# A graph convolution with mixture-of-experts attention on one core: another counting schedule, tiles aggregated in pairs, and the first head's weights loaded at once

## The chip, the cores and the metric

The kernel runs on one NeuronCore of a Trainium2 chip. The figure is the device time of one execution in microseconds, as a median over runs. The engines are TensorE (PE), VectorE (DVE), ScalarE (ACT), GpSimd (POOL) and SyncE (SP, which here only issues DMAs). Each works through its own list in order and waits on semaphores for the others.

## What is computed

Cut to what matters here; N = 1250 nodes, D = 1024, 40,000 edges, which come sorted by `dst`.

```python
ei = [edge_index, self loops]; row, col = ei
h = layernorm(x) @ W.T + b
deg = count(row) ** -0.5
x = x + segment_sum(deg[row] * deg[col] * h[col], row)
s = layernorm(x)                      # B = 1, S = 1250
# 16 heads, P = 64, 8 experts of which 2 are chosen per token and head
gv, go = top2 gates: sigmoid(s @ Wsel_v), sigmoid(s @ Wsel_o)
q, k = rope(s @ Wq), rope(s @ Wk);  v = sum_e gv_e * (s @ Wv_e)
o = softmax(q k^T / 8) v
s = ln(s + sum_h,e go_e * (o @ Wo_e)); s = ln(s + relu(s W1 + b1) W2 + b2)
return x + s
```

## The kernel before, in words

All matrices are split into a high and a low fp16 part (`_hi`, `_lo`), and a product is three matmuls: high by high, high by low, low by high. Nodes lie in NT = 10 tiles of T = 125.

**Counting.** The sum over edges is done as a dense product with the 1250 x 1250 count matrix. It is built in ten blocks `b`, one per 125 nodes, each cut into VB = 5 windows of 25 nodes. Edges lie in chunks of 125. For a chunk and a window VectorE makes two one-hot matrices (`one_hot`: `hot_src` L917 and `hot_key` L919, a pair), and TensorE multiplies them into the window's sum in PSUM (`count`, L1582). The pairs go through a ring of RING = 10 slots. Ahead of the blocks a plan is computed from the edges: where each window starts and how many rounds of the loop a block needs. The engines read it into registers (`rounds_of` two loads, `firsts_of` five). A block has SLOTS = 4 fixed pairs per window and then rounds of 4 more per window; with this input every block has one round, 40 pairs in all.

Between the pairs TensorE turns the block's tile of normalised x (`turn_tile`, L1573) and does `transform` (L1592 bias, L1598) of the tile before: h = x W.T, 48 matmuls in parts of 12 behind windows 1, 2 and 3 and behind the loop. ScalarE's order in a block is: statistics of the next tile, high part of the turned tile, `keep_raw` (copies h out of PSUM, L1269), `a_high` of the block before (L1302), `take_sums` (L1296, window sums out of PSUM). The sums go to DRAM and back in another shape (SP), get the self loop (`add_self`, L930) and are split (`a_high` on ScalarE, `a_low` on VectorE, L935). POOL splits the eight slabs of the weights W in blocks 0 and 1 (`split_transform`, L693, L697, L699) and normalises each tile (L742). After the last block TensorE sums the degrees (L1646, L1647).

**Aggregation.** Once h is scaled and split (VectorE L1007), TensorE goes through tiles `t` one by one: `aggregate(t)` is 40 matmuls over all blocks (L1665), `aggregate_low` two more here; between them stand the turned normalised tile `t-1` and its gate `logits` (24 matmuls, L1690). VectorE adds the input (`xb`, L1051), ScalarE takes statistics (L1350, L1353, L1356), VectorE normalises, takes low parts and chooses the two best experts; ScalarE's exponential is L1364.

**Head 0.** Each head needs eight chunks of projection weights (`wqkv`) and four of output weights, through two slots of `stage`: load, scaled high part and scaled copy on ScalarE (L1336, L1338 for head 0), low part on POOL (L787), and only then the next load. Before head 0 the output gates of all tiles are turned by TensorE (L1715), copied by VectorE (L1075) and written to DRAM (`goT_dram`), from where ScalarE's queue loads them spread (`load_gates`, L1395). The heads' work is ordered on each engine by a list written out by hand (`tensor_order`, `vector_order`, `scalar_order`), the same for all heads; head 0 has no `output` of a head before.

## Time and profile before

| | us |
|---|---|
| median of 3 runs | 3087.05 |
| lowest, highest | 3083.89, 3087.12 |
| profiled execution, its time | 3082.53 |
| its span, first to last instruction | 3080.7 |
| first one-hot of block 0, of block 1 | 30.64, 77.00 |
| end of the last block's loop | 343.19 |
| first projection of head 0 | 553.70 |

Times in the rows are microseconds from the span's start, unless marked ns. "[x <- E]" behind a row is how long the engine stood idle ahead of it, and what ended this.

### The profile page before, as it was taken

What the parts mean: (1) busy time and instruction counts of PE and PEld (TensorE: products, weight loads), DVE (VectorE), ACT (ScalarE), POOL (GpSimd) and SP (SyncE); (2) the same over time, 40 slices, a digit from 0 to 9 for tenths busy, and PEclk for the clock granted to TensorE, in tenths of its full rate; (3) what the DMA queues carried; (4) which work ended last, traced back from release to release, by engine and by line L of the source; (5) the groups of instructions that cost most, each with busy time, mean ns of one, the idle gap of its engine ahead of it and who ended that gap; (6) DMA issues with size and microseconds to landing.
All of it is one profiled execution on the core that took longest, in us unless ns stands there. A gap on an engine that the chain in (4) does not pass through costs nothing.

```text
span 3080.7 us, 53806 instructions
## 1 busy us (share of the span) xinstructions
PE 2866.2 (93%) x20209; PEld 1617.2 (52%) x20209; DVE 2001.9 (65%) x4490; ACT 1313.1 (43%) x2591; POOL 476.8 (15%) x334
## 2 busy tenths in 40 slices
PE   2878797799999999999999999999999999999988
PEld 1333354455555555555555556565655555555544
DVE  7656567475748575757666666757575757575875
ACT  1121244262626353535344444535353626262463
POOL 6000101220202020111111111111010202020430
PEclk9877799899999999999999999999999999999999
DMA  3211122521203030202020212121111212020344
GB/s 99 76 55 57 48 67 73 122 71 26 76 21 87 16 89 15 82 19 78 23 74 26 71 30 67 42 55 46 51 54 43 62 35 69 28 75 21 101 93 116
DMA packets 94387, 181.66 MB, mean 59 GB/s; under 512 B 8450, under 2 KB 56118, under 8 KB 94012
## 3 DMA queue, kind: packets, MB, share of 16 engines
q1 hardware_dynamic: 46170, 120.87, 13.1%
q10 hardware_dynamic: 43794, 41.93, 5.6%
q0 software_dynamic: 4176, 15.49, 2.4%
q8 instruction: 165, 2.70, 0.4%
q14 instruction: 82, 0.67, 0.1%
HBM read 160.98 MB, written 22.40 MB: 60 GB/s over the span
## 4 chain that ended last, share of the span: by engine, by line
PE 77%; DVE 15%; ACT 3%; issue 3%; DVEq 1%; DMA 1%; POOL 0%; SPq 0%; ACTq 0%; POOLq 0%
PE ps L1767 24%; PE ps L1734 24%; PE ps L1752 7%; PE ps L1598 4%; PE ps L1831 4%; PE ps L1796 2%; PE ps L1815 2%; PE ps L1816 2%; DVE pT L1145 2%; PE ps L1908 2%; DVE mx L1138 1%; PE ps L1886 1%; DVE h_lo L919 1%; DVE og L1171 1%; DVE vt L1128 1%
## 5 line engine op out<-in xcount | busy, mean ns | idle before, releaser
L1767 PE MATMUL ps<-wqkv_hi,xT_hi 128*128 128x512 f16 x1280 | 486.1, 380 | 3.2 <-DVE v L1117 3.2
L1734 PE MATMUL ps<-wo_hi,og_hi 128*128 128x512 f16 x1280 | 485.2, 379 | 2.9 <-DVE arena L1220 1.5
L1767 PE MATMUL ps<-wqkv_lo,xT_hi 128*128 128x512 f16 x1280 | 485.8, 379 | 0.0
L1767 PE MATMUL ps<-wqkv_hi,xT_lo 128*128 128x512 f16 x1280 | 485.6, 379 | 0.0
L1734 PE MATMUL ps<-wo_hi,og_lo 128*128 128x512 f16 x1280 | 485.0, 379 | 0.0
L1734 PE MATMUL ps<-wo_lo,og_hi 128*128 128x512 f16 x1280 | 484.9, 379 | 0.0
L1440 ACT ACTIVATE p<-ps,consts 125x500 f32<-125x500 f32 x400 | 269.2, 673 | 257.6 <-PE ps L1816 159.4
L769 POOL TENSOR_TENSOR wo_lo<-stage,wo_hi 128x1024 f16<-128x1024 f32 x64 | 150.7, 2355 | 1335.5 <-ACT stage L1475 1335.5
L1145 DVE TENSOR_TENSOR pT<-p,pT 125x500 f16<-125x500 f32 x400 | 299.0, 763 | 78.4 <-ACT pT L1442 78.4
L1151 DVE SCALAR_TENSOR_TENSOR arena<-ps,arena 125x512 f32<-125x512 f32 x312 | 214.3, 687 | 98.1 <-PE ps L1734 96.6
L1442 ACT ACTIVATE pT<-ps,consts 125x500 f16<-125x500 f32 x400 | 270.3, 676 | 0.0
L762 POOL TENSOR_TENSOR wqkv_lo<-stage,wqkv_hi 128x640 f16<-128x640 f32 x120 | 168.7, 1406 | 647.8 <-ACT stage L1463 647.8
L1138 DVE TENSOR_REDUCE mx<-ps 125x1 f32<-125x1000 f32 x160 | 190.7, 1192 | 106.4 <-PE ps L1796 106.2
L1752 PE MATMUL ps<-wqkv_hi,xT_hi 128*128 128x128 f16 x1280 | 223.0, 220 | 3.0 <-POOL tok L792 3.0
L1752 PE MATMUL ps<-wqkv_hi,xT_lo 128*128 128x128 f16 x1280 | 222.8, 219 | 0.0
L1752 PE MATMUL ps<-wqkv_lo,xT_hi 128*128 128x128 f16 x1280 | 222.7, 219 | 0.0
L1767 PEld LDWEIGHTS ps<-wqkv_hi,xT_lo 128*128 128x128 f16 x1280 | 125.3, 98 | 151.7 <-issue 0.8
L1734 PEld LDWEIGHTS ps<-wo_hi,og_lo 128*128 128x128 f16 x1280 | 124.7, 97 | 151.8 <-issue 0.3
L1767 PEld LDWEIGHTS ps<-wqkv_hi,xT_hi 128*128 128x128 f16 x1280 | 125.2, 98 | 142.2 <-DVE v L1117 7.7
L1815 PE MATMUL ps<-qkT 128*128 128x250 f16 x800 | 194.0, 273 | 3.5 <-ACT pT L1442 3.1
L1767 PEld LDWEIGHTS ps<-wqkv_lo,xT_hi 128*128 128x128 f16 x1280 | 125.4, 98 | 132.7 <-issue 0.6
L1816 PE MATMUL ps<-qb,kb 65*128 65x250 f16 x800 | 194.5, 273 | 0.0
(274 smaller groups left out, 5030.8 us busy)
## 6 DMA issues: line engine op xcount, KB each, us to landing
stage<-wqkv SPq DMA_DIRECT2D x128, 320.0 KB, 2.9
go_b<-goT_dram ACTq DMA_DIRECT2D x160, 250.0 KB, 4.2
stage<-wo SPq DMA_DIRECT2D x64, 512.0 KB, 3.9
xb<-x SPq DMA_DIRECT2D x20, 448.0 KB
a_dram<-h_hi SPq DMA_DIRECT2D x10, 560.0 KB
h_lo<-a_dram SPq DMA_DIRECT2D x10, 560.0 KB
x_dram<-xb SPq DMA_DIRECT2D x10, 500.0 KB
x_dram<-rowvecs POOLq DMA_DIRECT2D x10, 500.0 KB, 21.1
```

Source lines behind the costliest of these rows:

```text
L762: pool.tensor_tensor(wqkv_lo[:, c, :], stage[:, c % 2, 0:WQKV], wqkv_hi[:, c, :], ALU.subtract)\
L769: pool.tensor_tensor(wo_lo[:, c - KD, :], stage[:, c % 2, :], wo_hi[:, c - KD, :], ALU.subtract)\
L1138: chain.done(dve.tensor_reduce(mx[:, 0:1], ps[0:T, 0:2, 0:4 * T], mybir.AxisListType.XY, ALU.max))
L1145: dve.tensor_tensor(pT_lo[:, j % 2, 2 * u:2 * u + 2, :, 0:T], p_block(j, u), pT_hi[:, j % 2, 2 * u:2 * u + 2, :, 0:T], ALU.subtract).then_ ...
L1151: dve.scalar_tensor_tensor(into, ps[0:T, 6 + n % 2, :], 1.0 / (SQ * SW), into, ALU.mult, ALU.add)\
L1440: act.activation(p32[:, n % 2, :], scores, ACT.Exp, bias=consts[0:T, C_LNP:C_LNP + 1], scale=1.0 / (SQ * SQ * P ** 0.5))
L1442: act.activation(pT_hi[:, j % 2, 2 * u:2 * u + 2, :, 0:T], scores.rearrange("p (t s c) -> p t s c", t=2, s=CH), ACT.Exp, bias=consts[0:T, ...
L1734: last = pe.matmul(ps[:, 6 + half, :], o_part_[:, j % 2, k, a, :], w_part[:, k, half * HALF:(half + 1) * HALF], start=(k == 0 and o_part_ ...
L1752: last = pe.matmul(ps[:, 2 + i % 2, 0:2 * P], x_part[:, k, i, :], w_part[:, k, 0:2 * P], start=(k == 0 and x_part is xT_hi and w_part is w ...
L1767: last = pe.matmul(ps[:, values_bank(i), :], x_part[:, k, i, :], w_part[:, k, 2 * P:WQKV], start=(k == 0 and x_part is xT_hi and w_part is ...
L1815: pe.matmul(into, qkT[:, 1, 2 * u + a, :], qkT[:, 0, CH * j:CH * (j + 1), 0:T], start=True, stop=False)
L1816: last = pe.matmul(into, kb[:, 2 * u + a, :], qb[:, CH * j:CH * (j + 1), 0:T], start=False, stop=True)
```

## The change

It does five things. The counting's fixed part has LEAD = 6 pairs per window and a round STEP = 2 (the ring stays at ten), and the transform goes out in single steps of 6 matmuls behind pairs 2, 7, 11, 15, 19 and 23, the last two steps behind the loop. A tile is turned at the end of the block before, `take_sums` stands ahead of the raw copies on ScalarE, `a_low` of block b-2 stands behind pair 12, and degrees are summed block by block. POOL computes nothing in the counting: ScalarE takes the high parts of W and the normalisation, VectorE the low parts of W, in one instruction each. The first two tiles are aggregated together, block by block as h is split, and the rest in pairs, so that `aggregate_low` is entered once per pair. The first head's eight chunks are loaded at once to the place where later the exponentials lie (`pT`), which is free by then. And the turning of the output gates moves into head 0, at the places of its absent outputs (3, 0) and (3, 1).

```diff
-SLOTS = 4
-PASS = VB * SLOTS
+LEAD = 6
+STEP = 2
+FIXED = VB * LEAD
+ROUND = VB * STEP
...
+        pT_all = sb("pT", [128, 2 * 2 * NT * CH * PITCH], F16, att)
+        pT = pT_all[0:T, :]
+        first_stage = pT_all[:, :].bitcast(F32).rearrange("p (c n) -> p c n", c=KD)
...
-                    load_chunk(0, 0)
-                    load_chunk(0, 1)
+                    for c in range(KD):
+                        sp.dma_start(first_stage[:, c, :], head_of(wqkv, 0)[:, c, :]).then_inc(w_first[c], 16)
+                    sp.dma_start(rope[:, :, :], rtab).then_inc(rope_in, 16)
...
-            early = {0: range(0, 4), 1: range(4, KD)}
-            for b in range(NT):
-                for k in early.get(b, ()):
-                    split_transform(k)
-                if b == 2:
-                    pool.wait_ge(pool_chain, SPLIT * KD)
-                    pool.sem_inc(wg_split, 1)
-                    pool.dma_start(sel_stage, wsel).then_inc(sel_in, 16)
-                pool.wait_ge(rstd_ready, b + 1)
-                pool.tensor_scalar(xb[:, b % 2, :], xb[:, b % 2, :], mean2[:, b % 2:b % 2 + 1], rstd[:, b % 2:b % 2 + 1],
-                                   ALU.add, ALU.mult).then_inc(xn_ready, 1)
+            for k in range(2, KD):
+                pool.wait_ge(wg_split, k - 1)
+                pool.dma_start(w_stage[:, k % 2, :], wg[:, k, :]).then_inc(wg_in[k % 2], 16)
+            pool.wait_ge(wg_split, KD)
+            pool.dma_start(sel_stage, wsel).then_inc(sel_in, 16)
...
+            def low_of_transform(k):
+                dve.wait_ge(wg_high, k + 1)
+                dve.scalar_tensor_tensor(wg_lo[:, k, :], w_stage[:, k % 2, :], SW, wg_hi[:, k, :], ALU.mult, ALU.subtract)\
+                    .then_inc(wg_split, 1)
+            for k in range(2):
+                low_of_transform(k)
...
+            low_of_transform(2)
...
+                for number in range(FIXED):
+                    v, s = divmod(number, LEAD)
+                    slot, again = number % RING, number // RING
+                    if b:
+                        dve.wait_ge(hot_used[slot], ROUND // RING * before + FIXED // RING * b + again)
+                    elif again:
+                        dve.wait_ge(hot_used[slot], again)
+                    one_hot(slot, firsts[v] + s, v, b % 2)
+                    if number == 4:
                         low_of_turned(b, 0, 6)
...
+                    if number == 12 and b >= 2:
+                        a_low(b - 2)
+                    if number == 16 and b + 1 < NT:
+                        scale_of_tile(b + 1)
+                    if b == 0 and number in TRANSFORM_LOW:
+                        low_of_transform(3 + TRANSFORM_LOW.index(number))
+                    if b == 0 and number == 26:
+                        low_of_bias()
                 if b + 1 < NT:
                     block_keys(b + 1)
                     following = rounds_of(dve, b + 1)
+                with dve.Fori(0, rounds) as i:
+                    for number in range(ROUND):
+                        v, s = divmod(number, STEP)
+                        slot = number % RING
...
+                        dve.wait_ge(hot_used[slot], ROUND // RING * before + ROUND // RING * i + FIXED // RING * (b + 1))
+                        one_hot(slot, column, v, b % 2)
+                if b + 1 < NT:
                     firsts = firsts_of(dve, b + 1)
                 if b >= 1:
-                    a_low(b - 1)
+                    add_self(b - 1)
+            a_low(NT - 2)
...
+            add_input(0)
+            add_input(1)
+            norm_input(0)
+            norm_input(1)
+            low_of_turned(0, NT, 4)
+            low_of_turned(1, NT, 4)
+            sigmoid(0)
+            choose_best(0)
+            for t in range(2, NT):
+                add_input(t)
+                choose_second(t - 2)
+                norm_input(t)
+                sigmoid(t - 1)
+                if t == NT - 1:
                     low_of_turned(t, NT, 4)
-                if t >= 1:
-                    choose_second(t - 1)
+                choose_best(t - 1)
+                if t < NT - 1:
+                    low_of_turned(t, NT, 4)
+            choose_second(NT - 2)
+            sigmoid(NT - 1)
+            choose_best(NT - 1)
+            choose_second(NT - 1)
...
+                    if what == "output" and h == 0 and (j, n) == (3, 0):
+                        for par in range(2):
+                            dve.wait_ge(x1_out[par], 16 * (NT // 2))
+                        for tiles in (range(0, 4), range(4, 8)):
+                            take_goT(tiles).then_inc(goT_ready, 1)
+                    if what == "output" and h == 0 and (j, n) == (3, 1):
+                        take_goT(range(8, NT)).then_inc(goT_ready, 1)
...
             for b in range(NT):
+                if b >= 1 and b + 1 < NT:
+                    tile_statistics(b + 1)
                 if b + 1 < NT:
-                    tile_statistics(b + 1)
-                high_of_turned(b, 0, 6)
+                    normalise_tile(b + 1)
+                for part in range(SUM_BANKS):
+                    take_sums(b, part)
+                if b + 1 < NT:
+                    high_of_turned(b + 1, 0, 6)
                 if b >= 1:
                     keep_raw(b - 1)
                     a_high(b - 1)
-                for part in range(SUM_BANKS):
-                    take_sums(b, part)
             a_high(NT - 1)
...
+            statistics(0)
+            statistics(1)
+            high_of_turned(0, NT, 4)
+            high_of_turned(1, NT, 4)
+            exponential(0)
+            for t in range(2, NT):
                 statistics(t)
+                exponential(t - 1)
+                if t == NT - 1:
+                    scale_chunk(0)
+                    scale_chunk(1)
                 high_of_turned(t, NT, 4)
-                if t < NT - 1:
-                    exponential(t)
-            scale_chunk(0)
-            scale_chunk(1)
+            scale_chunk(2)
+            scale_chunk(3)
             exponential(NT - 1)
+            for c in range(4, KD):
...
+                        if h == 0 and j == 0:
+                            act.wait_ge(goT_ready, 3)
+                            act.dma_start(goT_dram, flat(goT[:, :, :])).then_inc(goT_out, 16)
+                            act.wait_ge(acc_ready, NT)
+                            act.wait_ge(goT_out, 16)
+                            load_gates(0)
+                            load_gates(1)
...
+            parts = {2: 0, 7: 1, 11: 2, 15: 3, 19: 4, 23: 5}
...
+                for number in range(FIXED):
+                    v, s = divmod(number, LEAD)
+                    if b and s == 0 and v % 2 == 0:
                         pe.wait_ge(window_out, SUM_BANKS * (b - 1) + v // 2 + 1)
...
+                    pe.wait_ge(hot_ready, ROUND * before + FIXED * b + number + 1)
+                    count(number % RING, v, v % 2 == 0 and s == 0)
+                    if number in parts and b >= 1:
+                        if b == 1 and parts[number] == 0:
+                            pe.wait_ge(wg_split, KD)
+                            pe.wait_ge(bias_rows_ready, 1)
+                        transform(b - 1, range(parts[number], parts[number] + 1))
+                    if number == 25 and b >= 2:
+                        degrees(b - 2)
...
+                    turn_tile(b + 1, 0, xb[:, (b + 1) % 2, :], 6)
                 if b >= 1:
-                    transform(b - 1, parts[VB])
+                    transform(b - 1, range(6, KD))
             transform(NT - 1)
...
+            degrees(NT - 2)
+            degrees(NT - 1)
...
+            for b in range(8):
+                pe.wait_ge(h_lo_ready, ONE + 2 * b + 2)
+                aggregate(0, (b,))
+                aggregate(1, (b,))
+            pe.wait_ge(h_lo_ready, ONE + 2 * NT)
+            aggregate_low(0)
+            aggregate(0, (8, 9))
+            aggregate(1, (8, 9))
+            for t in range(2, NT, 2):
+                pe.wait_ge(x1_ready, t - 1)
+                if t == 2:
+                    aggregate(t, range(5))
+                    turn_normed(0)
+                    aggregate(t, range(5, 8))
+                    turn_normed(1)
+                    logits(0)
+                else:
+                    aggregate(t, range(7))
+                    turn_normed(t - 1)
+                    aggregate(t, range(7, 8))
+                aggregate(t, (8,))
+                pe.wait_ge(x1_ready, t)
+                aggregate(t + 1, (0,))
+                aggregate_low(t)
+                aggregate(t, (9,))
+                logits(t - 1)
+                aggregate(t + 1, range(1, 7))
+                turn_normed(t)
+                aggregate(t + 1, range(7, NT))
+                logits(t)
...
+                    if what == "output" and h == 0 and (j, n) == (3, 0):
+                        turn_gates(range(0, 8))
+                    if what == "output" and h == 0 and (j, n) == (3, 1):
+                        turn_gates(range(8, NT))
```

Three places in the engines' order. First VectorE, at the turn from one block's loop to the next block, before:

```order
L919 TENSOR_SCALAR h_lo<-h_hi,keys 125x128
L963 REGISTER_ALU
L963 COMPARE_AND_BRANCH
L924 TENSOR_SCALAR keys<-edges 125x328
L571 TENSOR_LOAD plan
...
L576 TENSOR_LOAD plan
L576 ISA x2
L935 TENSOR_TENSOR aT_lo<-h_lo,aT_hi 125x10x125
L953 ISA
L917 ISA
L917 TENSOR_SCALAR h_hi<-h_hi,edges 125x256
```

and now:

```order
L976 COMPARE_AND_BRANCH
L585 TENSOR_LOAD plan
L585 ISA x2
...
L928 TENSOR_TENSOR h_lo<-h_lo,consts 125x125
L959 REGISTER_ALU
L915 ISA
L915 TENSOR_SCALAR h_hi<-h_hi,edges 125x256
L917 ISA
L917 TENSOR_SCALAR h_lo<-h_hi,keys 125x128
```

The keys and two of the seven loads (L580) now stand ahead of the loop, five (L585) behind it, and `a_low` is gone from here. Second TensorE, from the fixed pairs on (before, then now):

```order
L1582 MATMUL ps<-h_hi,h_lo 128x256
L1573 MATMUL ps<-consts,xb 128x125 x8
L1592 MATMUL ps<-h_lo 128x512 x2
L1598 MATMUL ps<-arena,xT_hi 128x512 x4
L1598 MATMUL ps<-arena,xT_lo 128x512 x2
L1598 MATMUL ps<-arena,xT_hi 128x512 x4
L1598 MATMUL ps<-arena,xT_lo 128x512 x2
L1615 REGISTER_ALU
L1582 MATMUL ps<-h_hi,h_lo 128x256
```

```order
L1700 COMPARE_AND_BRANCH
L1706 MATMUL ps<-h_hi,h_lo 128x1 x5
L1636 MATMUL ps<-consts,xb 128x125 x8
L1689 ISA
L1645 MATMUL ps<-h_hi,h_lo 128x256
...
L1655 MATMUL ps<-h_lo 128x512 x2
L1661 MATMUL ps<-arena,xT_hi 128x512 x4
L1661 MATMUL ps<-arena,xT_lo 128x512 x2
L1689 REGISTER_ALU
L1645 MATMUL ps<-h_hi,h_lo 128x256
```

The turn (L1573, now L1636) has moved from inside the fixed pairs to right behind the loop, and a count follows every 6 matmuls of the transform. Third ScalarE, in one tile of the aggregation (before, then now):

```order
L1356 ACTIVATE std<-square,consts 125x1
L1261 ACTIVATE xT_hi<-ps 128x8x125
L1364 ACT_TABLE_LOAD
L1364 ACTIVATE sig<-ps 125x256
L1350 ACTIVATE arena,mean<-xb 125x1024
```

```order
L1416 ACTIVATE std<-square,consts 125x1
L1424 ACT_TABLE_LOAD
L1424 ACTIVATE sig<-ps 125x256
L1293 ACTIVATE xT_hi<-ps 128x8x125
L1410 ACTIVATE arena,mean<-xb 125x1024
```

The exponential of the tile before now stands ahead of the turned copy of this tile.

## Rows read from the trace of the kernel before

**Rows 1.** First line of the page: the span and the count of instructions

```profile
span 3080.7 us, 53806 instructions
```

**Rows 2.** By stretch: us, busy PE, PEld, DVE, ACT, POOL (x count), clock, DMA share, GB/s

```profile
30.64:77.00 46.36, 16.35 (x53) 6.03 (x53) 40.86 (x83) 4.93 (x9) 31.81 (x25) 1.00 0.26 83
197.99:228.52 30.53, 24.76 (x103) 11.32 (x103) 18.53 (x85) 6.95 (x13) 1.36 (x1) 0.78 0.19 60
404.30:520.30 116.00, 103.22 (x592) 57.22 (x590) 90.62 (x160) 53.14 (x72) 7.35 (x8) 1.00 0.20 67
553.70:700.00 146.30, 134.66 (x1006) 78.39 (x1007) 88.60 (x193) 66.68 (x137) 31.20 (x24) 0.92 0.41 93
```

**Rows 3.** Timeline in one block of the counting: start us, us, engine, line, instruction

```profile
204.46 1.91 PE L1598 MATMUL ps<-arena,xT_hi 128*128 128x512 f16 x4
...
204.89 1.20 DVE L911 SCALAR_TENSOR_TENSOR xT_lo<-ps,xT_hi 128x1000 f16<-128x1000 f32 x1 [0.33 <-ACT xT_hi L1261]
...
219.57 0.28 DVE L917 TENSOR_SCALAR h_hi<-h_hi,edges 125x256 f16<-125x256 f16 x1
...
219.93 0.32 DVE L924 TENSOR_SCALAR keys<-edges 125x328 f32<-125x328 f32 x1
...
224.89 0.60 ACT L1269 ACTIVATE xT_hi<-ps 125x512 f32<-125x512 f32 x1 [20.03 <-PE ps L1598]
...
227.14 1.46 DVE L935 TENSOR_TENSOR aT_lo<-h_lo,aT_hi 125x1250 f16<-125x1250 f32 x1 [6.89 <-ACT aT_hi L1302]
...
228.52 0.28 DVE L917 TENSOR_SCALAR h_hi<-h_hi,edges 125x256 f16<-125x256 f16 x1
```

**Rows 4.** Chain of waits in the same block: start us, us, what

```profile
202.15 1.67 PE ps L1573 x8
...
208.59 0.44 PE ps L1582 x4
209.03 2.59 PE ps L1598 x12
```

**Rows 5.** Timeline of VectorE and POOL in block 0, and VectorE's first of block 1

```profile
30.64 2.21 DVE L917 TENSOR_SCALAR h_hi<-h_hi,edges 125x256 f16<-125x256 f16 x1 [5.21 <-issue]
...
41.33 2.13 POOL L699 TENSOR_TENSOR arena<-arena 128x1024 f16<-128x1024 f32 x1
41.40 2.14 DVE L917 TENSOR_SCALAR h_hi<-h_hi,edges 125x256 f16<-125x256 f16 x1
...
77.00 0.28 DVE L917 TENSOR_SCALAR h_hi<-h_hi,edges 125x256 f16<-125x256 f16 x1 [5.50 <-issue]
```

**Rows 6.** Timeline of the end of the counting

```profile
343.19 0.27 PE L1633 MATMUL ps<-h_hi,h_lo 125*128 125x1 f16 x5
...
349.90 1.36 ACT L1296 ACTIVATE h_hi<-ps 125x512 f32<-125x512 f32 x3
...
362.44 0.10 PEld L1646 LDWEIGHTS ps<-ones,aT_hi 125*128 125x128 f16 x1 [2.95 <-DVE aT_lo L935]
```

**Rows 7.** Chain of waits in the aggregation

```profile
404.27 1.29 DVE xb L1051
...
513.96 2.59 PE ps L1665 x12
516.56 2.78 PE ps L1690 x24
520.33 1.29 DVE xb L1051
```

**Rows 8.** Timeline between the last logits and head 0

```profile
535.93 0.38 ACT L1364 ACTIVATE sig<-ps 125x256 f32<-125x256 f32 x1 [1.97 <-PE ps L1690]
...
551.16 0.74 ACT L1338 ACTIVATE stage<-stage 128x640 f32<-128x640 f32 x1
...
552.04 1.39 POOL L787 TENSOR_TENSOR wqkv_lo<-stage,wqkv_hi 128x640 f16<-128x640 f32 x1 [0.28 <-ACT stage L1338]
```

**Rows 9.** DMA issues by line: KB each, median us to landing

```profile
goT_dram<-goT ACTq DMA_DIRECT2D x1, 625.0 KB, 6.0
```

313 lines of the change are left out of this document (141 added, 172 removed).

## The prediction

> **What bounds the kernel now.** I read the page first, then the busy time by stretch, then the timeline and the chain of waits around one block of the counting. The span is 3080.7 us [rows 1]. The stretches [rows 2] show where there is room. Head 0 runs from 553.70 to 700.00 with TensorE busy 134.7 of 146.3 us; the fifteen later heads and the tail are denser still, and the change doesn't touch their order. What it touches lies before 553.7 us. In one block of the counting TensorE is busy 24.76 of 30.53 us at a mean granted clock of 0.78, VectorE 18.53 us: neither is full, so waits set the period.
>
> The timeline of a block [rows 3] shows the waits. VectorE ends its loop and writes the next block's keys at 219.93, then does nothing until 227.14: `a_low` stands next in its order and waits for ScalarE's `a_high`, which stands behind `keep_raw`, which waited 20.03 us for the last of TensorE's transform at 224.89. Only after `a_low` does VectorE make the next one-hot, at 228.52. So each block is a ring: counting ends, TensorE does the last 12 transform matmuls with nothing beside it, ScalarE copies, VectorE splits, counting restarts. Inside the fixed rounds, four pairs of one-hots alternate with 12 transform matmuls of 2.59 us [rows 4], more than the ring of ten slots covers, and VectorE stands still there too.
>
> **The change, term by term** (times are of the profiled execution).
>
> *Blocks 1 to 9.* Every block has 40 one-hot pairs now (one round behind the fixed ones). With 6 fixed and 2 per round it has 30 + 10 = 40: nothing is saved in pairs. What is saved is waiting. VectorE's new work in a block: the 18.53 us busy now [rows 2] less about 0.8 (in each block one one-hot stands still beside POOL's normalisation, as those of [rows 5] but shorter; ScalarE has that work now), plus 0.15 for one small multiply. To this come the seven register loads of the plan. They are hidden today in the wait for `a_low`; where no such wait stood, ahead of block 1, they show bare: 5.50 us [rows 5]. Now two stand ahead of the loop and five behind it, always bare: 18.5 - 0.8 + 0.15 + 5.5 = 23.4 us. The Trainium skill, "DMA: Bandwidth & Descriptors", section on latency, puts the floor of such a load at about 0.6 us; seven of them would be 4.2 us, and the sum over nine blocks 12 us better than mine. My row says 0.79 each, and the row decides.
>
> TensorE's work in a block at full clock: 50 transform matmuls at 2.59/12 = 0.216, so 10.8; 40 counts at 0.11, so 4.4 [rows 4]; a turn of 1.67; half a microsecond of degree sums; 0.2 for the closing matmuls: 17.6 us. At today's mean clock of 0.78 the 15.2 us that scale become 19.5, and the block 21.9: still under VectorE's 23.4. The transform is now dealt out one step (6 matmuls, 1.3 us) per four or five pairs of 0.36 us [rows 3], which the ring covers. At the block's turn TensorE has the turn and two steps (about 4.3 us) beside VectorE's five loads (3.9 us). ScalarE takes the sums first; its raw copy then gates the first step, some 6 us after the loop's end, when VectorE is 2 us into its pairs and may be ten ahead. So VectorE sets the period, with little waiting: I take 24.0 us. Bounds: 23.4 (no wait) and 28 (below). Blocks 1 to 9 now take 343.19 - 77.00 = 266.2 us [rows 5, 6]; then 9 x 24.0 - 4.0 (no five loads after the last) = 212. **-54**.
>
> *Start and block 0.* Now VectorE's one-hots run from 30.64 to 77.00 with the loads; POOL splits the eight slabs of the weights beside them and single one-hots last 2.14 us instead of 0.27 [rows 5]. The stretch holds 31.8 us of POOL work [rows 2]. In the new order POOL computes nothing here, and block 0 is 14.4 us of pairs, five low parts of slabs and the bias at about 1.2 each (the nearest row is the 128x1000 split of 1.20 [rows 3]), one such split of the tile, and 7 loads: 14.4 + 7.2 + 1.2 + 0.8 + 5.5 = 29.1. Against it: three low parts stand ahead of the plan, and the third must wait for ScalarE's statistics of tile 0 and a reloaded slab, so the first one-hot comes about 5 us later, at 35.5 (bounds 3 and 10). Block 1 then starts at 64.6, or 65.3 with about 0.7 for a slab that VectorE waits for. **-11.7**.
>
> *End of the counting.* From the loop's end at 343.19 to the last sums taken at 349.90 ScalarE now waits behind the raw copies; the way through DRAM and the split takes 12.5 us more, and the degree matmuls begin at 362.44 [rows 6] and take some 5 us. New: the sums are taken at once, so the split is there at about +13; the transform of tile 9 (10.8 us after the two last steps of tile 8 and the copy) ends at about +18, and only the last two blocks' degrees stand behind it. Degrees ready at +18.5 instead of +24.6: **-6.1**, bounds 4 and 7.
>
> *Aggregation.* Adds of tiles 1 and 9 stand 116.1 us apart [rows 7], 14.5 us a tile, 29.0 a pair, TensorE busy 103 of 116 [rows 2]. TensorE's own work per pair is 2 x (8.64 + 0.43 + 2.78 + 1.2) = 26.1: that is the floor. Going through the new order with the durations I get 28.2. In a pair VectorE's list is 24.9 us long; the exponential now stands behind the statistics, and the second choice ahead of the normalisation, so the second tile's logits wait about 1.8 us for its low parts. Tiles 0 and 1 share the time in which the split of h runs, but TensorE starts that stretch cold, so tile 0 is ready 1.6 us later than now and tile 1 ten us earlier; by the logits of tile 2 this is worth 2.8. Three pairs give 2.5, and tile 9's add, no longer behind logits of tile 8, 3.7. Two chunks' scaling now stands ahead of tile 9's turned copy and gives 1.5 back. **-7.5**, bounds 0 and -18.
>
> *Hand-over to head 0.* Now 17.8 us pass between the last logits (535.93 [rows 8]) and the first projection (553.70 [rows 2]): six chunks come through two slots, each load behind POOL's release. With eight slots the loads lie under the last tile's statistics; what is left is the exponential, four chunks of two 0.74 us scalings, and POOL's 1.39 [rows 8]: 0.4 + 6.1 + 1.4 = 8. **-9.7**, bounds -6 and -12.
>
> *Head 0.* The turning of the gates costs TensorE ten transposes and VectorE three copies, about 4 us in slots where head 0 has no outputs. ScalarE now waits at its first maxima for the gates' way to DRAM, 6.0 us [rows 9], while VectorE still reduces two rough rows; four gate loads follow. **+2**, bounds 0 and +6.
>
> Sum: -54 - 11.7 - 6.1 - 7.5 - 9.7 + 2 = -87. The profiled execution took 3082.53 us (1.8 around its span), so 2995.5; the median of the three runs lies 4.5 above it, which gives **3000 us**.
>
> **The rivals.**
> 1. *TensorE becomes the bound of the counting because its clock stays low.* With the transform spread thin, the stretches in which it works without a gap are gone. At 0.60 mean clock 15.2/0.60 + 2.4 = 27.7, say 28 a block: 9 x 4 = 36 us less saved, **3036 us**. For it: today the granted clock is only 0.78 and four transform matmuls at the low level take 1.91 us [rows 3] where 12 take 2.59 at the high one; at the loop TensorE works 0.11 us in 0.36. Against: per step it has 1.3 + 0.5 us of work in 1.5 to 1.8. The Trainium skill, "TensorE: Matmul & The Clock Gate", Part 1, says the throttled state is the default and activity releases it, which speaks for this rival as soon as work is thinned; the trace's 0.78 agrees so far. Chance 0.2.
> 2. *Slower.* TensorE stays at 1.2 GHz through the whole counting. Then 2 x 15.2 + 2.4 = 32.8 a block, and the first step's wait for the raw copy is added bare, about 1.7: 34.5. Break-even is at 24 + 87/9 = 33.7; this is 9 x 10.5 = 94 worse than mine, **3094 us**. Against: a TensorE that full is not left at the low level in any dense row here. Chance 0.03.
> 3. *The waits only move:* VectorE waits for reloaded slabs in block 0 (each low part for a POOL-issued load), the first pair of the aggregation starts late and head 0's ScalarE gives 6 back. Start -2, aggregation 0, head 0 +6: 9.7 + 7.5 + 4 less saved, **3021 us**. Chance 0.15.
> 4. *The change doesn't do what it says:* a window spans nine chunks and a block needs a second round. Today that would take 60 pairs in a block, and there are 40 in each of ten. With no saving at all: 3087. Chance 0.02.
>
> My forecast has 0.6. Its own range is 2985 to 3015 (period 23.4 to 25, the other terms' bounds not all one way). The range for the time is **2984 to 3040**: down to the terms' better bounds, up over rivals 3 and 1. Within 0.2% (6 us, about what a measurement of this kernel can tell from none) only rival 4 falls: faster 0.95, same 0.02, slower 0.03.
>
> **What would show it.** A block's period near 24 us between first one-hots, with the register loads bare at its turn and no wait for `a_high`; VectorE's busy share in the counting near 0.75; block 1 starting near 65 us; no one-hot over 0.4 us in block 0; degrees near +18.5 behind the last loop; about 28 us per pair of tiles; the first projection 8 us behind the last logits; head 0 near 148 us. Wrong would be a clock below 0.65 with VectorE waiting for TensorE's slots, or a ScalarE that gates the turn of tiles.

## The result: 2969 us, 30 us better than predicted

The changed kernel takes 2969.26 us (median of 4 runs, 2967.63 to 2973.21), the kernel before 3086.64 in the same set: ratio 0.9623, 95% interval 0.9608 to 0.9639. Predicted were 3000, with a range of 2984 to 3040. So the direction was right, and the saving was 117 us instead of 87; the time lies below the range. The profiled executions stand 109.3 apart (3082.53 and 2973.21): the one of before was its kernel's fastest, the one of after its slowest. The account below is made against those 109.3.

### The profile page after: what moved, and what is told of

Same layout as the page of the kernel before. It is cut to its first block, busy times and chain, and to the rows that moved or that the text cites. A ratio compares the mean times of both kernels' runs of the same rounds, so it can differ in the third digit from the quotient of the medians.

```text
span 2971.4 us, 53739 instructions
## 1 busy us (share of the span) xinstructions
PE 2820.8 (95%) x20209; PEld 1607.9 (54%) x20209; DVE 1977.6 (67%) x4509; ACT 1332.5 (45%) x2609; POOL 422.6 (14%) x296
## 4 chain that ended last, share of the span: by engine, by line
PE 74%; DVE 16%; issue 5%; ACT 2%; DVEq 2%; DMA 1%; POOL 1%; ACTq 0%; POOLq 0%
PE ps L1821 25%; PE ps L1854 24%; PE ps L1837 7%; PE ps L1920 4%; PE ps L1885 2%; PE ps L1731 2%; PE ps L1904 2%; PE ps L1905 2%; DVE pT L1170 2%; PE ps L2001 2%; DVE h_hi L915 2%; DVE h_lo L917 2%; PE ps L1979 1%; DVE mx L1163 1%; DVE vt L1151 1%
## 5 line engine op out<-in xcount | busy, mean ns | idle before, releaser
L752 POOL TENSOR_TENSOR wqkv_lo<-stage,wqkv_hi 128x640 f16<-128x640 f32 x120 | 169.1, 1409 | 649.4 <-ACT stage L1518 649.4
```

Of the source, the lines that this page charges most:

```text
L752: pool.tensor_tensor(wqkv_lo[:, c, :], stage[:, c % 2, 0:WQKV], wqkv_hi[:, c, :], ALU.subtract)\
```

## The profile after

The page's first line and its first row of busy time:

```profile
span 2971.4 us, 53739 instructions
...
PE 2820.8 (95%) x20209; PEld 1607.9 (54%) x20209; DVE 1977.6 (67%) x4509; ACT 1332.5 (45%) x2609; POOL 422.6 (14%) x296
```

The stretches that answer to [rows 2]: block 0 of the counting, two blocks (not one), the aggregation from the third add to the last, head 0 (its first projection stands at 431.94, head 1's at 588.79). Columns as there.

```profile
29.35:56.76 27.41, 16.62 (x53) 5.84 (x53) 23.26 (x90) 9.00 (x12) 2.12 (x4) 1.00 0.32 103
127.22:170.94 43.72, 38.33 (x248) 20.99 (x247) 35.50 (x174) 16.69 (x27) 0.00 (x0) 0.96 0.30 82
308.93:406.78 97.85, 88.81 (x500) 50.40 (x497) 78.33 (x141) 46.50 (x63) 6.70 (x11) 0.97 0.23 75
432.50:588.95 156.45, 138.54 (x1014) 79.43 (x1012) 97.66 (x210) 66.50 (x137) 32.30 (x27) 0.90 0.37 81
```

A block takes 21.86 us, with VectorE busy 17.75 and TensorE 19.17 of them; before it was 30.53 with 18.53 and 24.76 [rows 2]. Nearly all the rest of VectorE's block, 3.8 of 4.1 us, is "issue", at two places. The granted clock over blocks 1 to 9 is 0.95; before it was 0.79. VectorE's timeline (L922 the keys, L928 `add_self`, L933 `a_low`):

```profile
48.73 0.33 DVE L922 TENSOR_SCALAR keys<-edges 125x328 f32<-125x328 f32 x1
50.76 0.28 DVE L915 TENSOR_SCALAR h_hi<-h_hi,edges 125x256 f16<-125x256 f16 x1 [1.70 <-issue]
...
56.76 0.28 DVE L915 TENSOR_SCALAR h_hi<-h_hi,edges 125x256 f16<-125x256 f16 x1 [2.33 <-issue]
...
135.00 0.33 DVE L922 TENSOR_SCALAR keys<-edges 125x328 f32<-125x328 f32 x1
137.00 0.29 DVE L915 TENSOR_SCALAR h_hi<-h_hi,edges 125x256 f16<-125x256 f16 x1 [1.67 <-issue]
...
142.79 0.29 DVE L928 TENSOR_TENSOR h_lo<-h_lo,consts 125x125 f32<-125x125 f32 x1 [2.12 <-issue]
...
148.79 1.45 DVE L933 TENSOR_TENSOR aT_lo<-h_lo,aT_hi 125x1250 f16<-125x1250 f32 x1
```

The two loads ahead of the loop leave 1.67 us of idle time, the five behind it 2.12, and `a_low`, which had 6.89 of waiting ahead of it [rows 3], has none. In the start the third slab's low part stands at 20.14 and delays nothing; block 0's first one-hot comes at 29.35, again behind 5.21 us of "issue", as in [rows 5]:

```profile
20.14 1.21 DVE L853 SCALAR_TENSOR_TENSOR arena<-arena 128x1024 f16<-128x1024 f32 x1
...
29.35 0.29 DVE L915 TENSOR_SCALAR h_hi<-h_hi,edges 125x256 f16<-125x256 f16 x1 [5.21 <-issue]
```

The chain of waits at the end of the counting and the start of the aggregation, to be read against [rows 6]: degrees summed, their root, h scaled, its low parts, the first aggregation.

```profile
265.52 0.03 ACT deg L1378
...
266.69 0.73 ACT h_hi L1388
267.44 4.43 DVE h_lo L1018 x2
271.88 0.05 issue
271.92 16.58 PE ps L1731 x64
```

ScalarE at the hand-over and in head 0, to be read against [rows 8]: the last exponential, the first `qk` taken, the gates on their way through DRAM, the first maxima, the first `qk` of head 1.

```profile
424.29 0.38 ACT L1424 ACTIVATE sig<-ps 125x256 f32<-125x256 f32 x1 [3.96 <-PE ps L1757]
...
434.71 0.28 ACT L1464 ACTIVATE qk<-ps 125x128 f32<-125x128 f32 x1 [4.46 <-PE ps L1837]
...
485.36 0.36 ACTq L1554 DMA_DIRECT2D goT_dram<-goT  x1
494.69 3.12 ACTq L1449 DMA_DIRECT2D go_b<-goT_dram  x4
497.85 0.38 ACT L1504 ACTIVATE qb<-ps 65x250 f16<-65x250 f16 x1 [12.12 <-issue]
...
593.36 0.28 ACT L1464 ACTIVATE qk<-ps 125x128 f32<-125x128 f32 x1 [2.07 <-issue]
```

The same two `qk` rows of the kernel before:

```profile
561.55 0.28 ACT L1409 ACTIVATE qk<-ps 125x128 f32<-125x128 f32 x1 [9.65 <-issue]
...
704.46 0.28 ACT L1409 ACTIVATE qk<-ps 125x128 f32<-125x128 f32 x1 [2.07 <-issue]
```

From the last exponential to head 1 it was 704.46 - 535.93 = 168.5 us and is 593.36 - 424.29 = 169.1. Put together, from these marks (the root of the degrees ends at 368.23 before, 265.70 after; the last loop at 343.19 and 249.19, by TensorE's closing matmuls):

| stretch | before | after | saved | predicted |
|---|---|---|---|---|
| start and block 0 | 77.00 | 56.76 | 20.2 | 11.7 |
| blocks 1 to 9 | 266.2 | 192.4 | 73.8 | 54 |
| last loop to degrees | 25.0 | 16.5 | 8.5 | 6.1 |
| to the last exponential | 167.7 | 158.6 | 9.1 | 7.5 |
| to head 1 | 168.5 | 169.1 | -0.5 | 7.7 |
| heads 1 to 15, tail | 2376.2 | 2378.0 | -1.8 | 0 |

## The experiments

Each starts from the changed kernel (2969.3, ratio 0.9623). They ran in four sets of four with their own runs of the kernel before (medians 3084.1 to 3086.1), so differences are taken between ratios, times 3086: 0.001 is 3 us. Each interval is about 0.0013 to either side, that of the changed kernel 0.0015, so a difference between two of them is uncertain by about 0.002, or 6 us. The times of e3, e5, e6, e7, e8, e12, f2 and f3 alone don't tell them from the changed kernel; what is said of these runs rests on their traces.

| run | median us | ratio | against the changed kernel, us |
|---|---|---|---|
| e1 loads twice | 3005.2 | 0.9744 | +37 |
| e2 loads together | 2976.8 | 0.9647 | +7 |
| e3 loads behind long operations | 2968.7 | 0.9629 | +2 |
| e4 `a_low` at the turn | 3010.2 | 0.9762 | +43 |
| e5 first loads without tests | 2961.9 | 0.9604 | -6 |
| e6 loads spread | 2970.2 | 0.9626 | +1 |
| e7 x1 transfers later | 2964.9 | 0.9613 | -3 |
| e8 gates ahead | 2973.5 | 0.9641 | +6 |
| e9 GpSimd normalises | 2979.5 | 0.9655 | +10 |
| e10 GpSimd splits the slabs | 2981.1 | 0.9669 | +14 |
| e11 one tile at a time | 2985.2 | 0.9678 | +17 |
| e12 selection split early | 2968.7 | 0.9626 | +1 |
| f1 two slots | 2980.9 | 0.9653 | +9 |
| f2 slots and gates as before | 2972.5 | 0.9624 | 0 |
| f3 four and four | 2976.2 | 0.9640 | +5 |
| f4 improved | 2939.5 | 0.9525 | -30 |

### What a register load costs: e1, e2, e5

```diff
 e1: behind the loop
+                    firsts_of(dve, b + 1)
                     firsts = firsts_of(dve, b + 1)
 e2: ahead of the loop
                     block_keys(b + 1)
-                    following = rounds_of(dve, b + 1)
 e2: behind it
+                    following = rounds_of(dve, b + 1)
                     firsts = firsts_of(dve, b + 1)
 e5: in firsts_of
-    engine.value_load(plan[...], min_val=0, max_val=NCH - 1)
+    nc.s_assert_within(engine.value_load(plan[...]), 0, NCH - 1, skip_runtime_bounds_check_because=...)
```

> The changed kernel, but VectorE makes the five register loads of the next block's first chunks twice behind each loop (the first five are thrown away): 45 loads more in blocks 1 to 9. The prediction's account (every bare load costs 0.79 us, a seventh of 5.50): 3.9 us a block, +35 us, 3005. Rival (a group of loads costs a fixed 1.4 us and some 0.15 for each, from the 1.67 us of the group of two and the 2.12 of the group of five in the changed kernel): 0.75 a block, +7 us, 2976.

> The changed kernel, but the two loads ahead of the loop stand with the five behind it: one group of seven, as ahead of the first block, where such a group took 5.2 us. The prediction's account (5.5 us for seven loads, wherever they stand): the block grows by 5.4 - 3.8 = 1.6 us, +14 us, 2983. Rival (fixed price of a group plus a little for each load): one fixed price less, 7 x 0.15 + 1.4 = 2.5 instead of 3.8, -12 us, 2957, and the 5.2 us of the first group then belong to the start and not to loads.

> The changed kernel, but the five loads of the first chunks come without the two bound tests that stand behind each (the two loads of the round counts keep theirs), so the five loads follow each other directly. If the price of 0.8 to 0.9 us for a load (ten loads 6.47 us, five 2.13) is that of a load whose result is tested before the next may start: the five take 1 us or less, and what the queue hides covers them: -2 us a block, -18 us, 2951. If it is the price of the load itself: no change, 2969.

The group of `add_self` in the costliest groups from 60 to 250 us shows the idle time ahead of it, which is that of the loads behind the loop. One row each of the changed kernel, e1, e2 and e5 (busy, mean ns of one | idle before, releaser):

```profile
L928 DVE TENSOR_TENSOR h_lo<-h_lo,consts 125x125 f32<-125x125 f32 x9 | 2.6, 289 | 19.2 <-issue 19.2
```

```profile
L928 DVE TENSOR_TENSOR h_lo<-h_lo,consts 125x125 f32<-125x125 f32 x7 | 2.0, 290 | 45.3 <-issue 45.3
```

```profile
L928 DVE TENSOR_TENSOR h_lo<-h_lo,consts 125x125 f32<-125x125 f32 x8 | 2.3, 290 | 35.6 <-issue 35.6
```

```profile
L930 DVE TENSOR_TENSOR h_lo<-h_lo,consts 125x125 f32<-125x125 f32 x9 | 2.6, 289 | 7.5 <-issue 7.5
```

Per block that is 2.13 us for five loads, 6.47 for ten, 4.45 for seven, 0.83 for five without tests. e1's time came out as the prediction's price says (+37, 35 expected), and the rival with a small price per load fell. e2 fits neither side: +7, between +14 and -12. What one load costs stands in the chain of waits, where each is shown by itself (DVEq is VectorE's sequencer, which takes the instructions in order). Ahead of block 1 in the kernel before:

```profile
73.42 0.30 DVEq L576
...
74.02 1.22 DVEq L576
```

Behind a loop of the changed kernel, from the first of five loads to `add_self`:

```profile
139.70 0.26 DVEq L585
...
140.33 0.30 DVEq L585
140.63 0.04 DVE h_lo L917
...
142.18 0.30 DVEq L585
...
142.79 0.07 DVE h_lo L928
```

And in e5, without tests:

```profile
138.33 0.31 DVEq L585
138.67 0.31 DVEq L585
```

Loads with tests follow each other 0.62 us apart, of which the load is 0.30; without tests 0.34 us apart. Behind the loop the first of them starts at 139.70, while VectorE works on the last one-hots until 140.68: 1.0 of 3.1 us is hidden. The two ahead of the loop start when the keys end (135.37) and hide nothing. The row of 5.50 us, from which the prediction took 0.79 a load, holds six loads of this 0.62 and one that lasts 1.22 instead of 0.30. Up to 250 us there is one or more of these long loads (0.5 to 1.3 us) in every group of seven in e2 and of ten in e1, one a block among e6's single loads, and none in the changed kernel's groups of two and five behind the first one-hot. So e1 came near the prediction's price because its groups hold long loads too, and the time of e1 doesn't show that the price was right: 10 x 0.62 = 6.2, less 0.6 hidden, plus about 0.9 for long loads is its 6.47, and e2's 4.45 is 4.3 - 1.0 and about 1.1 for the same. What a long load waits for isn't shown. e5's loads without tests leave 1.3 us a block less bare; part of it is lost again, as `a_low` then waits 0.75 us a block for ScalarE. In its trace the root of the degrees ends 9.0 us earlier (256.70); by the ratios it is 6 us.

### Whether loads can be hidden: e3, e6

```diff
 e3: in the fixed pairs (e6: one load each at pairs 7, 10, 14, 18, 21, 24, 27)
                     if number == 4:
                         low_of_turned(b, 0, 6)
+                        following = rounds_of(dve, b + 1)
                     if number == 12:
                         a_low(b - 2)
+                        next_firsts = firsts_of(dve, b + 1)
```

> The changed kernel, but the two loads stand behind the turned tile's low part (1.19 us) and the five behind a_low (1.46 us), both in the fixed rounds, and nothing is loaded at the block's turn. If a load waits in the instruction queue beside the long operation: up to 1.2 + 1.5 us hidden in each block, -15 to -24 us, 2945 to 2954. If a load begins only when VectorE has nothing left to do: the 3.8 us stay, only moved, within 3 us of 2969.

> The changed kernel, but the seven loads stand one by one in the fixed rounds, three or four one-hot pairs (1.1 to 1.4 us) apart, none at the block's turn. If VectorE's queue runs ahead of its arithmetic by a couple of operations, so that a load of 0.8 us is partly hidden each time: 3.8 us a block fall to 2 or less, VectorE's period to 20, and TensorE's 19.3 us of work become the next bound: -15 to -18 us, 2952. If each load stops VectorE for its 0.8 us: 5.6 instead of 3.8, +16 us, 2985.

Both times are unchanged, but not because the loads stay bare. The groups of e6, 60 to 250 us:

```profile
L922 DVE TENSOR_SCALAR h_hi<-h_hi,edges 125x256 f16<-125x256 f16 x352 | 98.8, 281 | 20.1 <-issue 15.9 <-DVE keys L929 3.6 <-PE ps L1655 0.3
...
L916 DVE SCALAR_TENSOR_TENSOR xT_lo<-ps,xT_hi 128x1000 f16<-128x1000 f32 x8 | 9.6, 1202 | 8.9 <-ACT xT_hi L1303 8.9
```

"Issue" is 15.9 us over eight blocks, 2.0 a block instead of 3.8 (e3: 2.5): the loads do hide in part. But VectorE now comes to the turned tile's low part at pair 4 before ScalarE has made the high part, and waits 1.1 us a block there (in e3 too); 0.45 more go to the loop's first one-hot behind the keys. One stall went and the next in line took its place.

### The wait for `a_low`: e4

```diff
-                    if number == 12 and b >= 2:
-                        a_low(b - 2)
...
                     add_self(b - 1)
+                    a_low(b - 1)
```

> The changed kernel, but the low part of a block's counts is made at the end of the next block's loop again, where VectorE waits for ScalarE's high part, and so for the raw copies and the last transform step. The account in which this wait was the main loss of the kernel before: behind the loop come TensorE's turn (1.7) and two steps (2.6), the raw copies (1.8), the high part (1.3) and a_low itself (1.4), which hide only the five loads (2.1): some 5.5 us a block, +50 us, 3019. Rival (the gain came from POOL's work and the smaller fixed part of the block's turn, and the wait for the high part is short in the new order of ScalarE): 1.5 us a block, +14 us, 2983.

+43, of the 74 us that blocks 1 to 9 gained: the removed wait is the larger part. TensorE's work stands in the same ring, and its granted clock is 0.89 here between 60 and 250 us, 0.95 in the changed kernel; no run separates what the clock alone gave. The group of `a_low` shows 35.1 / 7 = 5.0 us of waiting a block:

```profile
L933 DVE TENSOR_TENSOR aT_lo<-h_lo,aT_hi 125x1250 f16<-125x1250 f32 x7 | 10.2, 1464 | 35.1 <-ACT aT_hi L1332 35.1
```

### The split of the rounds: f3

```diff
-LEAD = 6
-STEP = 2
+LEAD = 4
+STEP = 4
```

> The changed kernel, but with four one-hot pairs per window in the fixed rounds and four in the loop, as before (40 pairs a block both ways); transform steps and low parts stand in the 20 fixed pairs at the same share of the way. If the split of the rounds only changes where the steps fall: VectorE's period stays 21.9, TensorE has six steps of 1.3 us beside 20 pairs of 0.36 us (13.1 us of work in 7.2 and the low parts' 2.7) and the ring of ten slots doesn't cover that: VectorE waits about 1.5 to 3 us a block, +14 to +27 us, 2983 to 2996. Rival (the ring covers it, and the split is worth nothing): within 3 us of 2969.

+5 us, at the edge of what the times can tell; in the trace the root of the degrees ends 5.0 us later, a period of 22.4. So the split is worth some 0.5 us a block, far less than the first account and a little more than the rival. It isn't where the prediction's 20 us in the blocks are.

### GpSimd beside VectorE: e9, e10

```diff
 e9: GpSimd, tiles 2 to 9
+                pool.tensor_scalar(xb[:, t % 2, :], xb[:, t % 2, :], mean2[...], rstd[...], ALU.add, ALU.mult)
 e10: GpSimd, eight slabs; ScalarE's and VectorE's parts go
+                split(wg_hi[:, k, :], wg_lo[:, k, :], w_stage[:, k % 2, :], pool_chain, SPLIT * k)
```

> The changed kernel, but GpSimd normalises tiles 2 to 9 in the counting again, once in each block; everything else stays. The prediction's account (a one-hot of VectorE stands still beside it, 0.8 us a block): +0.8 x 8 = +6 us, 2976. Rival (GpSimd's operations beside the one-hots were the larger part of the loss before): 3 us a block, +24 us, 2993.

> The changed kernel, but GpSimd splits the eight slabs of the transform's weights again, in three operations each beside the plan and block 0, and ScalarE and VectorE have no part in it. The prediction's account (the split beside the one-hots made block 0 longer, and VectorE's own eight low parts of 1.2 us cost less): block 0 goes back to the 40.6 us that it took before the change between its first one-hot and the next block's keys, from 19.4, less some 2 us since its new order waits for nothing else: +19 us, 2988. Rival (block 0 was long by its place in the ring, not by GpSimd): VectorE saves five low parts in block 0, -6 us, and three before it, -3 us: 2960.

In e10 the one-hots of block 0 take 602 ns in the mean (28 to 69 us); in the changed kernel 278. First e10, then the changed kernel:

```profile
L915 DVE TENSOR_SCALAR h_hi<-h_hi,edges 125x256 f16<-125x256 f16 x40 | 24.1, 602 | 7.0 <-issue 6.9
```

```profile
L915 DVE TENSOR_SCALAR h_hi<-h_hi,edges 125x256 f16<-125x256 f16 x70 | 19.5, 278 | 9.4 <-issue 9.2
```

Its first one-hot comes at 35.44 (6.1 us later), and the way from there to the next keys takes 26.4 us instead of 19.4. So GpSimd's split cost this start 13 us. The 38.6 us that were expected for the way didn't come: before, it took 40.6, but e10's GpSimd starts on the slabs at 12.85 us, and more of its work lies ahead of the one-hots. e9's time gives 1.2 us a block where the prediction had 0.8; in its trace the mean `hot_src` takes 299 ns instead of 279, which over 40 is the prediction's 0.8.

### The aggregation: e11, e12

```diff
 e11: TensorE (and ScalarE's and VectorE's lists) in the order of before
+            for t in range(NT):
+                aggregate(t, par, range(5), False)
+                aggregate_low(t, par)
...
 e12: the selection weights' split, off GpSimd
+            act.activation(wsel_hi[:, :, :], sel_stage, ACT.Copy, scale=SW)
+            dve.scalar_tensor_tensor(wsel_lo[:, :, :], sel_stage, SW, wsel_hi[:, :, :], ALU.mult, ALU.subtract)
```

> The changed kernel, but tiles are aggregated one after the other in the order of before, with ScalarE's and VectorE's order of before around it (the weights stay in eight slots, four of them scaled ahead of the last exponential). The prediction's account (pairs are worth 7.5 us, the changed trace shows about 9 from the root of the degrees to the last logits): +8 to +10 us, 2978. Rival (the stretch got shorter by TensorE's clock and by the split of h, not by the pairs): within 3 us of 2969.

> The changed kernel, but the selection weights are split by ScalarE (high part) and VectorE (low part) while both wait for the last block's counts on their way through DRAM, instead of by GpSimd in three operations beside the split of h. If GpSimd's operations are what holds VectorE's low parts of h up for 4 us (one pair of them took 4.43 us): the first aggregation starts 3 to 4 us earlier, -3.5 us, 2966. If they are slow for another reason, or TensorE was not yet waiting: within 1 us of 2969.

e11: +17, more than the 7.5 of the prediction and the 9.1 of the trace. From the degrees to the last add the changed kernel's profiled execution takes 141.1 us, e7's and e8's 137.2 and 137.5 with the same aggregation, e11's 155.0. In that one execution the clock was 0.94 between 309 and 366 us and the pairs took 28.7, 29.1 and 27.4; where it was 1.00 all took 27.4. So against e11 the pairs save 14 to 18 us. Against the kernel before the whole stretch gained less, for e11 isn't as fast as that kernel: from the root of the degrees to the last exponential it takes 171.4 us, the kernel before 167.7, the changed kernel 158.6 and e7 and e8 154.2. The gain is 9.1 us in the profiled execution and 13.5 at full clock. Most of e11's 3.7 us lie ahead of its first add (26.5 us behind the root instead of 23.4). There GpSimd's split of the selection weights runs beside the low parts of h, where before it was over at 370.5, ahead of them at 371.45: the change brought this collision along, and e12, which takes it away, starts the aggregation 3.1 us earlier.

In e12 the chain shows the low parts of h at 1.42 instead of 4.43 us and the aggregation starting 3.1 earlier (first the chain of e12):

```profile
267.33 1.42 DVE h_lo L1018 x2
268.76 0.05 issue
268.80 15.58 PE ps L1734 x64
```

The medians don't show these 3 us (ratio 0.9626 against 0.9623): by the trace the edit helps there, by the times it isn't told from nothing. In the same execution head 1 comes 171.1 us behind the last exponential instead of 169.1, so 2 of the 3 us are gone again.

### The hand-over and head 0: e7, e8, f1, f2

```diff
 e7: GpSimd
+            split_outputs(0)
             for t in range(NT):
                 pool.dma_start(x1_dram[...], rowvecs[4]..., accum_op=ALU.add)
+            split_projections(1)
 e8: turning, copies and the way to DRAM ahead of head 0, as before
 f1: SP, six of the eight chunks
+                sp.wait_ge(w_split, SPLIT * (c - 1))
 f2: e8 and f1
```

> The changed kernel, but GpSimd starts its ten adding transfers to the x1 rows behind head 0's output weights instead of ahead of them. If the gates' way to DRAM (9.3 us instead of 6.0) and the first output weights' load (10 us) are slowed by these ten transfers, and head 0 loses by it: head 0 falls from 156.4 us towards 152, -3 to -5 us, 2965. If head 0's extra time comes from ScalarE's place alone: within 1 us of 2969.

> The changed kernel, but the gates are turned and sent to DRAM ahead of head 0, as before; the eight slots of the weights stay. The prediction's account (head 0 +2, so nearly all of the turning was bare ahead of it): transposes, copies and 6 us of transfer back between the last choice and head 0, about +12 on the way to head 0 and -2 in it: +10, 2979. The account of the changed trace (turning inside head 0 costs 10 us of it): +12 - 10, 2971.

> The changed kernel, but only two chunks of the first head's weights are in flight at a time, each further one behind GpSimd's release, as before; the gates stay inside head 0. The prediction's account (six chunks through two slots cost 9.7 us ahead of the first projection): +10 us, 2979. Rival (the loads would come in time anyway, and the gates' way was the whole of the hand-over): within 2 us of 2969.

> The changed kernel, but with both edits at the hand-over undone: two chunks in flight and the gates turned and sent ahead of head 0. If the two chains (weights, gates) lie side by side ahead of head 0, the longer one sets its start, and undoing both costs little more than undoing the gates alone (2973.5 with that one undone): 2974 to 2976. If they add up, as the prediction summed them: 2973.5 + 9.7 = 2983.

| from the last exponential | to the first `qk` | to head 1's | 
|---|---|---|
| before | 25.6 | 168.5 |
| f2 both as before | 25.1 | 168.9 |
| e8 gates ahead | 27.4 | 171.9 |
| f1 two slots | 16.2 | 175.2 |
| changed kernel | 10.4 | 169.1 |
| e7 x1 transfers later | 10.7 | 163.4 |

f2 is the finding here: with both edits undone the stretch takes as long as with them. Ahead of head 0 there were two chains side by side, the weights through two slots and the gates through the choice, TensorE, VectorE and DRAM. [Rows 8] show the weights' end at 552.04, but ScalarE couldn't take its first `qk` before 561.55, behind the gates. Taking away the weights' chain alone gains nothing (e8 isn't better than f2); with the gates moved, the weights' slots are worth 6 us in the trace and 9 by the ratios (f1), where the prediction had 9.7. But the gates' way then stands inside head 0. What it meets there, the transfers in the stretch of 480 to 540 us of the changed kernel show (KB each, median us from issue to landing):

```profile
x_dram<-rowvecs POOLq DMA_DIRECT2D x10, 500.0 KB, 21.7
stage<-wo SPq DMA_DIRECT2D x2, 512.0 KB, 8.6
...
goT_dram<-goT ACTq DMA_DIRECT2D x1, 625.0 KB, 9.3
```

and those of e7 from 470 to 540 us:

```profile
stage<-wo SPq DMA_DIRECT2D x2, 512.0 KB, 3.8
...
goT_dram<-goT ACTq DMA_DIRECT2D x1, 625.0 KB, 3.2
```

GpSimd's ten adding transfers, 5 MB, collided with both. Moved back, the gates take 3.2 instead of 9.3 us, the output weights 3.8 instead of 8.6, and the stretch is 5.7 us shorter in the trace (by the ratios 3 us, which alone would tell nothing).

### An improved version: f4

```diff
+    one load of seven at pairs 10, 13, 16, 19, 22, 25, 28, the first chunks' without tests
-                    if number == 4:
+                    if number == 8:
                         low_of_turned(b, 0, 6)
+    e7's and e12's edits
```

> The changed kernel with four edits: the first chunks' loads without bound tests and all seven loads one by one among the later fixed pairs; the turned tile's low part at pair 8 instead of 4, so that VectorE need not wait for ScalarE's high part (0.8 to 1.4 us in the runs with loads moved); the adding transfers to x1 behind head 0's output weights; the selection weights split early. VectorE's block then is 17.75 + 0.45 + some 0.7 for the loads = 18.9, less than TensorE's 19.3, which becomes the bound at about 20: 9 x 1.9 = 17 us; x1 5; selection 0 to 4. Sum -22 to -26: 2945. Rival (TensorE's clock falls when it has no gaps to spare, or its own two loads come on top): the counting stays at 21.5, and only 8 us are won, 2961.

2939.5 us, ratio 0.9525 (0.9512 to 0.9538): 30 us better than the changed kernel, 5 more than expected. In the traces the counting gives most of it: the root of the degrees ends 23.9 us earlier, where 17 were expected, and head 1 comes 162.2 us behind the last exponential instead of 169.1. The low part's move to pair 8 wasn't run by itself. A stretch of seven blocks of it (135.52 us, 19.4 a block) and the one-hots' group from 60 to 240 us:

```profile
77.39:212.91 135.52, 121.42 (x863) 70.65 (x861) 127.01 (x603) 58.02 (x91) 0.00 (x0) 1.00 0.32 90
```

```profile
L924 DVE TENSOR_SCALAR h_hi<-h_hi,edges 125x256 f16<-125x256 f16 x345 | 97.2, 282 | 6.7 <-DVE keys L931 3.6 <-issue 1.5 <-PE ps L1663 0.5
```

"Issue" is 1.5 us over all blocks: loads placed singly between queued pairs cost nearly nothing here, five of the seven without tests. The second half of the account (TensorE then sets 20 us) missed: its work scales with the clock, and at 1.00 it needs 121.42 / 7 = 17.3 of 19.4 us; VectorE, busy 18.1, is still the fuller engine. The largest wait left is `a_low`'s for ScalarE, 9.5 us over ten blocks.

## Why the prediction missed, point by point

- **Blocks 1 to 9.** The step that failed is "two stand ahead of the loop and five behind it, always bare: 18.5 - 0.8 + 0.15 + 5.5 = 23.4 us", and the 0.6 added to make 24.0. VectorE's busy time was forecast at 17.85 and is 17.75; no transform step makes it wait. The term of 5.5 us is what was wrong: the loads show 3.8 us. Seven at 0.62 are 4.3, not 5.5, for the price of 0.79 came from a row with a long load in it; and 1.0 us of the five behind the loop is hidden. A few tenths for entering the loop come on top. With 21.86 instead of 24.0 this is 19 of the 20 us. The Trainium skill, "DMA: Bandwidth & Descriptors", section on latency, has a floor of about 0.6 us for such a load, which the prediction set aside for its row. With the two tests the trace agrees with the page (0.62); without them e5's 0.34 us goes below it. By the page the forecast would have been 12 us lower, an estimate of 2988, still 19 above the time.
- **Start and block 0.** The mechanism held (e10: 14 us). Two sizes were off: the plan was forecast 5 us late behind the third slab, and 35.5 became 29.35; and five of block 0's loads and the two ahead of its loop show 4.0 instead of 5.5, with no wait for a slab.
- **End of the counting.** 16.5 instead of 18.5 us. The transform of tile 9 takes 11.0 us (10.8 forecast), but it ends 15 us behind the loop and not 18: the two steps and the copy ahead of it are over at 253.3, 4.1 us behind the loop, where the forecast leaves some 7.
- **Aggregation.** Forecast 28.2 us a pair; 27.4 at full clock. The 7.5 us became 9.1 in the profiled execution and 13.5 in those at full clock.
- **Hand-over and head 0.** Here it was too good: 7.7 us were forecast, nothing came. By its own marks the hand-over came out: 7.65 us from the last exponential to TensorE's first projection, where 8 were forecast. The failed step is what this was counted for in the sum: it read the hand-over's end from TensorE's first projection and left out that ScalarE stood until 561.55 behind the gates, which had covered the weights. "+2" for head 0 was 10.7 by TensorE's first projections (156.85 against 146.19), with 6.0 us for a transfer that took 9.3 beside ten others.
- **The rivals.** Rival 1 (clock low) didn't come: 0.96 in the two blocks above, though the work is spread. The Trainium skill, "TensorE: Matmul & The Clock Gate", Part 1, has activity release the throttled state; at a TensorE busy 19.2 of 21.9 us the trace agrees. Rival 3's part on head 0 did come, its parts on the start and the aggregation didn't. Rivals 2 and 4 didn't: every block has its 40 pairs.

Of the 30 us between forecast and median, the terms in the trace make 22; the other 8 are that the two profiled executions lie at opposite ends of their runs. The 5.21 us ahead of the very first one-hot are loads too: the chain shows seven from 24.18 to 29.2. Not settled: what a long load waits for, and how some 16 of the 74 us of blocks 1 to 9, which neither e4 nor e9 nor f3 gives back, divide among the clock, ScalarE's new order and the single steps.

## What to carry to other kernels

A price read from one row holds only for that row: look into it before dividing it by a count, for here one load of seven was an outlier, and ask what stands ahead of it in the queue. In these traces a register load takes 0.62 us with its two bound tests and 0.34 without, and next to nothing shows when it stands alone between short queued operations, so place loads singly and drop bound tests that nothing needs. When two chains run side by side to the same start, the shorter one is worth nothing until the longer is gone, so follow every engine's first instruction of the next stage and not only the busiest one's. And a transfer that is moved meets other company: look at which queues are busy where it lands.

## What was not expected of the hardware

- The two bound tests behind a register load are nearly half of its price: 0.62 us with them, 0.34 without. Five loads behind a loop leave 2.13 us idle with them, 0.83 without. In groups of seven or ten one or two loads take 0.5 to 1.3 us instead of 0.3.
- A VectorE split of 125x512 stood almost still beside one GpSimd subtraction of 128x2048. The two rows of the changed kernel's timeline, and VectorE's next:

```profile
266.59 4.06 POOL L714 TENSOR_TENSOR wsel_lo<-arena,wsel_hi 128x2048 f16<-128x2048 f32 x1
```

```profile
267.44 3.76 DVE L1018 SCALAR_TENSOR_TENSOR h_lo<-xT_hi,dis,h_hi 125x512 f16<-125x512 f32 x1 [0.20 <-ACT h_hi L1388]
271.13 0.74 DVE L1018 SCALAR_TENSOR_TENSOR h_lo<-xT_lo,dis,h_hi 125x512 f16<-125x512 f32 x1
```

- The same 625 KB transfer to DRAM took 9.3 us in the changed kernel, 3.2 with the ten adding transfers moved behind it (e7), and 6.0 in the kernel before.
